# Norms staged through DRAM and applied to the sums, longer lags in the layer passes, six slots in the bucket pass

## The edit

The norm is no longer per edge. In layer 0 ScalarE copies, for each chunk, the table's 12 columns for its nodes (16 types x 12) into `norms_on`, three groups ahead; SyncE stores them to `norms_table` in DRAM. In every layer SyncE fetches a group's norms with two DMAs, each of which repeats them over 64 partitions, and VectorE multiplies the sums by them while it moves them out of PSUM, in place of ScalarE's copy. `hot` is a plain one-hot. Types are no longer turned, and nothing is looked up by TensorE. Rings of three become rings of five; `hot` is made two groups ahead, `nodes` runs two groups behind `sums`, the window four, its addition five. Bucket counts are accumulated in PSUM, the starting counts of each group are kept by ScalarE, and a group's places are taken in two steps. In the message pass `turn` is two groups ahead and `hidden` one. The bucket pass has six slots and makes its one-hots two groups ahead; its groups are rounded up to 726.

```diff
-SITER = 3
+SITER = 6
+AHEAD = 3
-                link(dve, nc.vector.tensor_scalar(key[:, :], tmp_i, float(HALF - CW // 2), 1.0, ALU.mult, ALU.add))
+                link(dve, nc.vector.tensor_scalar(key[:, :], etf[:, :], float(CW), 1.0, ALU.mult, ALU.add))
...
-        def norm_pass():
...
+                    def store_norms(i, s):
+                        n = i * SLOTS + s
+                        sp.wait_ge(norms_staged, n + 1)
+                        sp.dma_start(norms_table[bass.ds(n, 1)].rearrange("o r u -> (o r) u"), norms_on[:, s]
+                                     ).then_inc(norms_out[s], 16)
+
+                    def fetch_norms(i, s):
+                        n = i * SLOTS + s
+                        if fill:
+                            sp.wait_ge(norms_out[s], i * 16 + 16)
+                            nc.sync.sem_inc(sp_go, 1)
+                        at_least(sp, sums_ready, n - SLOTS + 1)
+                        nc.sync.sem_inc(sp_go, 1)
+                        for h in range(2):
+                            r = slice(h * (R // 2), (h + 1) * (R // 2))
+                            frm = norms_table[bass.ds(n, 1), r, :] if first_round else norms_round[r, :].unsqueeze(0)
+                            sp.dma_start(norm_in[h * D:(h + 1) * D, s].rearrange("p r c n -> p r (c n)"),
+                                         frm.to_broadcast([D, R // 2, U])).then_inc(norms_in[s], 16)
...
                         for s in range(SLOTS):
+                            if fill and not (last and s + AHEAD >= SLOTS):
+                                store_norms(*step(i, s, AHEAD))
                             if not first:
                                 sp.wait_ge(gathered[s], i * (16 * C))
                             sp.dma_start(idx_ring[:, s, :], idx[:, columns(i, s)]).then_inc(idx_ready[s], 16)
+                            fetch_norms(i, s)
...
-                        at_least(pe, window_added, n)
+                        pe.wait_ge(window_added, n + 1)
...
                         if rank:
+                            at_least(pe, place_taken, n)
...
+                            ins.then_inc(ranks_made, 1)
+                            pe.wait_ge(begun_ready, n + 1)
+                            nc.tensor.matmul(bank(COUNTS, BK), ones[0:1, :], begun_at[0:1, TRIPLE[s], :],
+                                             start=True, stop=False)
...
-                            if not (first and s < 1):
-                                nodes(*step(i, s, -1))
                             if not (first and s < 2):
-                                gather_window(*step(i, s, -2))
+                                nodes(*step(i, s, -2))
+                            if not (first and s < 4):
+                                gather_window(*step(i, s, -4))
...
-                    def keep_sums(i, s):
...
+                    def stage_norms(i, s):
+                        n = i * SLOTS + s
+                        at_least(act, norms_out[s], i * 16)
+                        nc.scalar.sem_inc(act_go, 1)
+                        for c in range(C):
+                            node = act.value_load(chunk_base[0:1, bass.ds(n * C + c, 1)], min_val=0, max_val=NP - 1)
+                            ins = nc.scalar.copy(norms_on[:, s, c * CW:(c + 1) * CW], cnt[:, bass.ds(node, CW)])
+                        ins.then_inc(norms_staged, 1)
...
-                        at_least(dve, sums_made, n - 1)
-                        if look:
-                            dve.wait_ge(norm_step, 3 * n + 3)
+                        at_least(dve, sums_made, n - SLOTS + 1)
...
-                            ins = nc.vector.tensor_scalar(hot[:, TRIPLE[s], c, :], iota[:, 1:2 * HALF + 1], key[:, k],
-                                                          norm[:, k], ALU.is_equal, ALU.mult)
+                            ins = nc.vector.tensor_scalar(hot[:, s, c, :], iota[:, 1:2 * HALF + 1], key[:, k],
+                                                          None, ALU.is_equal)
...
+                    def norm_sums(i, s):
+                        n = i * SLOTS + s
+                        at = sums_bank[s] * BANK
+                        dve.wait_ge(sums_made, n + 1)
+                        dve.wait_ge(norms_in[s], i * 32 + 32)
+                        at_least(dve, nodes_made, n - SLOTS + 1)
+                        nc.vector.tensor_tensor(sums_sb[:, s], ps[:, at:at + C * HALF].rearrange(
+                            "p (c r n) -> p r c n", c=C, n=CW), norm_in[:, s], ALU.mult).then_inc(sums_ready, 1)
...
-                            if not (last and s + 1 >= SLOTS):
-                                ii, ss = step(i, s, 1)
-                                if look:
-                                    norm_of_group(dve, n + 1, ss, ii)
-                                make_hot(ii, ss)
-                            make_spread(i, s)
-                            if not (first and s < 1) and (count or rank):
-                                take_buckets(*step(i, s, -1))
+                            if not (last and s + 2 >= SLOTS):
+                                make_hot(*step(i, s, 2))
+                            if not (first and s < 1) and rank:
+                                take_ranks(*step(i, s, -1))
+                            if not first:
+                                add_window(*step(i, s, -5))
                             if not (last and s + 1 >= SLOTS) and (count or rank):
                                 make_buckets(*step(i, s, 1))
-                            if not (first and s < 2):
-                                add_window(*step(i, s, -2))
+                            norm_sums(i, s)
+                            make_spread(i, s)
+                            if not (first and s < 1) and rank:
+                                take_places(*step(i, s, -1))
...
         def message_pass(windowed):
...
-                            hidden(i, s)
+                            if not (last and s + 1 >= SLOTS):
+                                hidden(*step(i, s, 1))
+                            if not (last and s + 2 >= SLOTS):
+                                turn(*step(i, s, 2))
                             if windowed:
                                 spread_window(i, s)
-                            if not (last and s + 1 >= SLOTS):
-                                turn(*step(i, s, 1))
                             filt(i, s)
...
         def bucket_pass():
...
-                            if s + 1 < SITER:
-                                place_onehot(i, s + 1)
-                            elif not last:
-                                place_onehot(i + 1, 0)
+                            if not (last and s + 2 >= SITER):
+                                place_onehot(i + (s + 2) // SITER, (s + 2) % SITER)
...
-        window_rounds(norm_pass)
+        fetch((chunk_base, dst_idx[0:1, :]))
```

More of the change, by code:

```diff
@@ L40 @@
 TRIPLE = (0, 1, 0, 1, 2)
[L41 to L43 removed]
+RING = SLOTS * C * 2 * HALF
+SIDE = C * BK + (SLOTS * C * BK + 1) // 2 + 3 * BK
+AHEAD = 3
+assert NSG - NG - 2 <= P and ZR * DM + SIDE <= TILES * D and BK * C <= BANK and BK <= P and P * C >= NG
 assert NG * GE == E and ITERS * SLOTS == NG and NB * GB == NK and QG * C == GB and BLOCKS * BT == TILES
@@ L161, in gnn_program @@
         at += PAIRS * P
[L162 to L168, removed]
+        hid_t = ring[:, at:at + 3 * PAIRS * P].rearrange("p (b e) -> p b e", b=3)
+        at += 3 * PAIRS * P
+        assert at <= TILES * D and RING + SLOTS * W <= TILES * D and SITER * C * P <= TILES * D
+        nodes_sb = sb("nodes_sb", [U, SLOTS, D])
+        spread = x_rows[0:U, RING:RING + SLOTS * W].rearrange("u (b w) -> u b w", b=SLOTS)
+        x_flat = x1[:, :, :].rearrange("p t d -> p (t d)")
+        side = x_flat[:, ZR * DM:ZR * DM + SIDE]
+        norms_on = side[0:R, 0:SLOTS * U].rearrange("r (s u) -> r s u", s=SLOTS)
         place = side[:, 0:C * BK].rearrange("p (c b) -> p c b", c=C)
-        bucket_b = side[:, C * BK:C * BK + 3 * C * BK // 2].bitcast(BF16).rearrange("p (s c b) -> p s c b", s=3, c=C)
-        hid_t = side[:, 0:PAIRS * P]
+        begun_at = side[:, SIDE - 3 * BK:SIDE].rearrange("p (b k) -> p b k", b=3)
+        bucket_b = side[:, C * BK:SIDE - 3 * BK].bitcast(BF16)[:, 0:SLOTS * C * BK].rearrange(
+            "p (s c b) -> p s c b", s=SLOTS, c=C)
         attr_flat = loc_or_attr[:, 0:SLOTS * C * D]
@@ L224, in gnn_program @@
         types_ready = psem("types_ready")
-        types_turned = psem("types_turned")
-        types_t_ready = psem("types_t_ready")
-        norms_made = psem("norms_made")
+        norms_out = [psem(f"norms_out{s}") for s in range(SLOTS)]
+        norms_in = [psem(f"norms_in{s}") for s in range(SLOTS)]
         onehot_made = psem("onehot_made")
-        norm_step = psem("norm_step")
-        hi_made = psem("hi_made")
+        norms_staged = psem("norms_staged")
+        begun_ready = psem("begun_ready")
+        place_taken = psem("place_taken")
```

(145 more changed lines are left out.)

192 lines of the change are left out of this document (61 added, 131 removed).

## The program it belongs to

```python
# x: (12500, 64); src, dst, edge_type: (400000,); edge_attr: (400000, 64); f32
h = relu(layernorm(x))
for l in range(3):                                   # R = 16 relations
    m = einsum('nd,rdh->rnh', h, W[l])[edge_type, src]
    seg = dst * 16 + edge_type
    norm = 1.0 / maximum(segment_sum(1, seg), 1.0)   # by node and type
    h = segment_sum(m * norm[seg], dst) + h @ Wroot[l] + b[l]
    if l < 2: h = relu(h)
x = x + h
g = relu(layernorm(x))
f = silu(edge_attr @ Wf1.T + bf1) @ Wf2.T + bf2
y = g + segment_sum(f * (g @ Wl.T + bl)[dst], src)
out = x + layernorm(y) * gamma + beta
```

## Where the time went without the edit

| What | Value |
|---|---|
| Median of 3 runs | 23,959.92 us |
| Profiled execution | 23,942.44 us, span 23,940.6 us |
| TensorE busy, at a mean granted clock of 0.639 | 14,196.0 us (59%) |
| VectorE busy | 9,762.5 us (41%) |
| ScalarE busy | 2,780.5 us (12%) |
| GpSimd busy | 12,085.8 us (50%) |
| L690, gathers of the layers, 9375 of them | 9,034.3 us, 964 ns each |
| L613, look-up of norms in layer 0 | 1,494.2 us |
| L604, types turned in layer 0 | 437.5 us |

### Its profile

How to read it: one execution, slowest core, us unless ns; L and a number is a source line. 1 busy time by engine, 2 the same in 40 slices (tenths; PEclk the granted TensorE clock), 3 DMA queues, 4 the chain that set the end, 5 groups by cost and what they waited for, 6 DMA issues and landing times. The chain is left out here.

```text
span 23940.6 us, 383475 instructions
## 1 busy us (share of the span) xinstructions
PE 14196.0 (59%) x112674; PEld 11809.4 (49%) x112675; DVE 9762.5 (41%) x27990; ACT 2780.5 (12%) x6312; POOL 12085.8 (50%) x12517
## 2 busy tenths in 40 slices
PE   3378888888854444444446666666655555554576
PEld 1167777777744444444435555555544334343455
DVE  5644444444433333333346666666611111111266
ACT  0011111111110000000000000000011111111100
POOL 0055555555545555555546666666455555565300
PEclk5555555555556666666667777777666666666799
DMA  1000000000011111111121111111122222222232
GB/s 34 0 19 19 19 19 19 19 19 19 19 23 20 20 20 20 20 21 21 20 73 21 21 21 21 21 21 21 25 63 65 65 65 65 64 65 64 72 91 82
DMA packets 1690225, 834.23 MB, mean 35 GB/s; under 512 B 1182464, under 2 KB 1487488, under 8 KB 1687549
## 3 DMA queue, kind: packets, MB, share of 16 engines
q0 software_dynamic: 401280, 428.31, 7.8%
q1 hardware_dynamic: 1288859, 404.89, 7.3%
HBM read 664.94 MB, written 160.65 MB: 34 GB/s over the span
## 5 line engine op out<-in xcount | busy, mean ns | idle before, releaser
L690 POOL DMA_INDIRECT rows<-h_table,idx_ring x9375 | 9034.3, 964 | 7986.3 <-issue 3195.0
L955 POOL DMA_INDIRECT bucketed<-xn,slot_ring x3125 | 3040.7, 973 | 2276.4 <-DVE xn L1068 1341.2
L706 PE MATMUL ps<-xn,rows 128*64 128x96 f32 x37500 | 3311.5, 357 | 195.2 <-DMA rows<-h_table,idx_ring 152.8
L822 DVE TENSOR_SCALAR xn<-iota,shift 60x64 f32<-60x64 f32 x1875 | 488.7, 261 | 6879.4 <-issue 2530.0
L716 PE MATMUL ps<-wpair,xn 128*60 128x64 f32 x30000 | 3176.9, 288 | 41.4 <-issue 40.4
L815 DVE TENSOR_SCALAR xn<-iota,key,norm 128x192 f32<-128x192 f32 x9375 | 2987.0, 384 | 405.4 <-remote 175.2
L716 PEld LDWEIGHTS ps<-wpair,xn 128*60 128x60 f32 x30000 | 3015.6, 198 | 117.5 <-issue 43.8
L706 PEld LDWEIGHTS ps<-xn,rows 128*64 128x64 f32 x37500 | 2795.9, 215 | 508.2 <-issue 352.9
L743 PE MATMUL ps<-xn,ones_b 128*128 128x98 bf16 x6250 | 692.9, 266 | 2706.2 <-issue 1472.1
L779 ACT COPY xn<-ps 128x480 f32<-128x480 f32 x1875 | 1048.3, 559 | 8575.0 <-PE ps L706 5998.2
L743 PEld LDWEIGHTS ps<-xn,ones_b 128*128 128x128 bf16 x6250 | 505.9, 131 | 2795.1 <-issue 2787.0
(11 more groups left out here) (207 smaller groups left out, 14523.9 us busy)
## 6 DMA issues: line engine op xcount, KB each, us to landing
rows<-h_table,idx_ring POOLq DMA_INDIRECT x9375
loc_or_attr<-bucketed SPq DMA_DIRECT2D x723, 162.5 KB, 2.2
loc_or_attr<-in_edge_attr_dram SPq DMA_DIRECT2D x625, 160.0 KB
xn<-in_dst_dram SPq DMA_DIRECT2D x625, 96.0 KB
bucketed<-xn,slot_ring POOLq DMA_INDIRECT x3125
xn<-in_dst_dram SPq DMA_DIRECT2D x625, 64.0 KB
idx_ring<-idx SPq DMA_DIRECT2D x1875, 2.5 KB
loc_or_attr<-wxh_table SPq DMA_DIRECT2D x1250, 16.0 KB
```

The source lines that it names most:

```text
L690: nc.gpsimd.indirect_dma_start(out=rows[:, s, c, :], out_offset=None, in_=htab, in_offset=bass.IndirectOffsetOnAxis(ap=idx_ring[:, s, c:c ...
L706: ins = nc.tensor.matmul(ps[h * D:(h + 1) * D, at:at + HALF], rows[:, s, c, :], hot[:, TRIPLE[s], c, h * HALF:(h + 1) * HALF], start=True, ...
L822: nc.vector.tensor_scalar(spread[:, TRIPLE[s], :], iota[0:U, 0:W], shift[:, bass.ds(n, 1)], None, ALU.is_equal).then_inc(spread_ready, 1)
L955: nc.gpsimd.indirect_dma_start(out=bucketed, in_=msgs[:, s, c, :], in_offset=None, out_offset=bass.IndirectOffsetOnAxis(ap=slot_ring[:, s, ...
```

## On the chip

The edit cost 21.3% of the run time.

The changed kernel takes 29,063.26 us (median of 8 runs, 29,051.28 to 29,095.83) against 23,958.73 us before (median of 8 runs): a ratio of 1.2132, 95% interval 1.2118 to 1.2145. It is 5,105 us slower.

A forecast was written before the change was run, and what follows sets the result against it. The prediction took late-landing gathered rows, near 8 us a group, as the bound, with layer 0 held by TensorE. Gains of 470, 190 and 220 us, about 880 off 23,960, gave 23,050 us, range 21,000 to 23,750.

The forecast's parts named there:

- the 470 us: Layer 0: with look-up and type transposes off TensorE and norm arithmetic off VectorE, 0.75 us x 625 groups = 470 us gained.
- the 8.1 of the forecast: Layer 0: a group falls by 0.75 us from 8.85 us to the gathers' rate, near 8 us.
- The strongest way to the slower side: All three layers: 1024 norm packets a group don't hide, adding 1.2 us a group, 2,300 us in 1875 groups; slower 0.10.
- the likeliest case: All three layers: 1024 norm packets a group hide, as about 1,300 do in the message pass; 23,050 us; faster 0.87.
- The slower case: Whole kernel: unhidden norm packets add 2,300 us, less the 700 won, giving 25,500 us; slower 0.10.
- Layers 1 and 2 and the message pass: These three passes: looser chains may win 0.1 us a group each, 190 us.
- rows that land late: Layer 1: gathered rows land late, five groups in flight, so TensorE idles over 10 us at once.
- fixed 8 us for 640 rows: Layers 1, 2 and message pass: a shared rate near 8 us a 640-edge group, which more lag doesn't raise.
- The bucket pass: Bucket pass waits on loads; six slots bring 1.87 us a group near TensorE's 1.31, to 1.55: 220 us saved.

## Afterwards

### Why the prediction was wrong

**The main cause: a new wait put the gathers in line.** In layer 0 of the changed kernel SyncE waits for ScalarE to stage the norms of the group three ahead, stores them, and only then fetches the row indices of the present group. ScalarE stages them only behind a node copy that follows the sums of the group before. So each gather starts after the sums of the group before it, and a group takes 18.18 us where it took 8.85; over 625 groups that is 5,830 us, against 5,105 us measured for the whole kernel, whose other passes gained some 670 us. With the store alone moved from SyncE to ScalarE, layer 0 took 9.03 us a group and the kernel 23,635 us, 3.2% faster than before on the same chip. With the indices put ahead of the store it took 12.20 us a group. With norms staged four groups ahead in place of three it stayed at 18.20.

**Layer 0 was forecast to gain 470 us; this step failed, and by its sign.** The prediction counted what leaves TensorE and VectorE (look-up, transposes, norm arithmetic). That part held: TensorE's busy time in layer 0 fell from 7.1 to 3.8 us a group. It put the new waits at nothing: it didn't follow the three in-order engines that the norms now pass through. Each wait of the new chain looks harmless, since norms are asked for three groups early; but an engine that waits early also holds back what stands behind the wait. The Trainium skill (PSUM — Partial Sum Buffer, Engine vs sequencer instructions) says that the queues of ScalarE, VectorE and GpSimd are strictly first in, first out. The trace agrees for ScalarE: the staging started at 4015.00, behind the node copy at 4014.21, though it needed nothing from it; and SyncE, which that section doesn't name, behaved in the same way: its fetch of indices at 4018.77 came behind the store at 4018.28.

**Without the ring the 470 us were not there either.** With the store moved to ScalarE, TensorE had 4.0 us of work a group in layer 0, and a group still took 9.03 us, not the 8.1 of the forecast. (How long layer 0 of the kernel before takes on that chip was not recorded.) GpSimd's gathers before, and with ScalarE's store, show what changed:

```profile
4009.94 0.95 POOL L690 DMA_INDIRECT rows<-h_table,idx_ring  x1 [2.90 <-PE ps L706]
...
4018.76 0.95 POOL L690 DMA_INDIRECT rows<-h_table,idx_ring  x1 [2.87 <-PE ps L706]
```

```profile
4010.35 1.28 POOL L649 DMA_INDIRECT rows<-h_table,idx_ring  x1 [9.98 <-DMA idx_ring<-idx]
...
4038.45 1.02 POOL L649 DMA_INDIRECT rows<-h_table,idx_ring  x1 [9.34 <-DMA idx_ring<-idx]
```

Before, GpSimd issued five gathers and then waited nearly 3 us for TensorE's sums, group by group. With TensorE relieved and the lags longer it issued fifteen back to back (between 3,000 and 4,200 us 24 of its 46 unbroken series were of fifteen; before, all 135 were of five), while the other engines hardly moved (last section), and then waited over 9 us for indices: 28.1 us for three groups. So GpSimd did wait for TensorE before, as the prediction had it, but what took the place of that wait was no quicker. How the 9.03 us divide between that slowing and the new work of the norms no run shows.

**The strongest way to the slower side was named wrongly.** It was the cost of the norms' packets, 1024 a group, at 1.2 us a group in all layers. The count was wrong: with the fetches of norms in all layers SyncE's queue carried 1,589,273 packets against 1,288,859 before, 160 more a group over 1875 groups, and as many when a fetch brought one type only. With one type of eight fetched, an eighth of the bytes in as many packets, the kernel with ScalarE's store took 107 us less of 23,635. So the traffic is nearly hidden, as the likeliest case had it, and the slower result came from a mechanism that the prediction didn't have at all. The slower case was put at 25,500 us and the range reached up to 23,750, so nothing in it stood for a serial ring. (Two slips in its sums change nothing here: 23,960 less 880 is 23,080 and not 23,050, and the slower case takes off 700 us of gains where 880 were counted.)

**Layers 1 and 2 and the message pass: the sum right by luck, the reason wrong.** They were to win 0.1 us a group each, 190 us. From first to last issue layer 1 won 220 us and the message pass 54, and layer 2 lost 83: 190 us together, of parts that miss. The prediction read a gather issued from 8801 us and used near 8841 as rows that land late. But windows of 2 us in layer 1 of the kernel before (columns: busy of PE, PEld, DVE, ACT, POOL, clock, DMA share, GB/s) show the opposite:

```profile
8808.00:8810.00 2.00, 0.00 (x0) 0.00 (x0) 0.00 (x0) 0.00 (x0) 1.69 (x2) 0.50 0.17 33
8810.00:8812.00 2.00, 0.00 (x0) 0.00 (x0) 0.00 (x0) 0.00 (x0) 1.39 (x2) 0.50 0.14 24
8812.00:8814.00 2.00, 0.00 (x0) 0.00 (x0) 0.00 (x0) 0.00 (x0) 1.45 (x2) 0.50 0.13 27
8814.00:8816.00 2.00, 0.37 (x5) 0.38 (x5) 0.96 (x4) 0.21 (x1) 0.00 (x0) 0.50 0.10 16
8816.00:8818.00 2.00, 2.00 (x26) 1.87 (x23) 1.71 (x7) 0.00 (x0) 0.00 (x0) 0.50 0.04 1
```

The DMA engines move data while GpSimd issues and stop 2 us after it stops, so there is no backlog. And the other three engines are the ones that stand still, until GpSimd pauses. The gather of 8801.36 is used near 8841 because GpSimd runs four groups ahead of the sums. It issued two groups' gathers in 12.4 us (8801.36 to 8813.76) and then waited 5.0 us for TensorE's sums, while the DMA engines' share fell to 0.04, so no fixed 8 us for 640 rows set this pace. In layer 0 of the changed kernel the last of five gathers ended its issue at 4009.13 and the sums began at 4010.71: rows land in 1.6 us. The Trainium skill (Perfetto Trace Analysis, DMA Instruction — SWDGE (GPSIMD)) says that the profiler's end of such an instruction is when its descriptors have been generated and not when the data has moved; the 1.6 us fit that. With rows a quarter as long little changed (23,753 against 23,635 us, on two chips). With three gathers of five, all else kept, the layers fell to 5.70, 5.21 and 5.37 us a group and the kernel to 17,994 us. So what holds layers 1 and 2 at 8 us a group goes with the number of gathers that GpSimd issues (or of rows: both were cut together, and TensorE's clock rose with it). That it is what the other engines can't do beside the issues is argued from the timelines and not tested by itself; the message pass, whose five issues a group are scatters, was in no experiment.

**The bucket pass: mechanism right, size off.** It waited on its loads, and six slots and one-hots two groups ahead were to bring it near TensorE's 1.31 us, to 1.55 us a group, and save 220 us. They saved 476 us (1,326 to 850). VectorE's waits for loads fell from 424 us to 27.5, and TensorE is now busy without a gap, at 1.17 us a group. The mis-sized term is the 1.31 us, which is the time from the start of the first of a group's ten matmuls to the end of the tenth. Each lasts 0.28 us and they overlap, so by estimate they start (1.31 - 0.28) / 9 = 0.11 us apart, and ten of them take 1.14 us when the next group's follow at once. The slots and the one-hots were not changed apart from each other.

### What to carry to other kernels

Before a transfer with a wait is put into an engine's stream, write down for each engine in order what stands behind that wait, and follow the chain until it leaves the group: if it comes back to the group before, the passes run one after the other, however many groups ahead the data is asked for. Let the engine that makes the data issue its store, so that no other has to wait for it. In a profile such a ring shows as several engines that each wait once a group, for most of the group (here 12 to 16 of 18 us). And count a DMA's packets in a trace before pricing them: 1024 were priced here, and 160 went out.

### What the runs showed that I had not expected

While GpSimd issues several groups' indirect DMAs back to back, the other engines crawl. The timeline of the kernel with ScalarE's store, in layer 0:

```profile
4018.18 0.94 POOL L649 DMA_INDIRECT rows<-h_table,idx_ring  x1 [0.30 <-issue]
...
4019.39 0.32 PE L665 MATMUL ps<-xn,rows 128*64 128x96 f32 x1 [0.29 <-issue]
...
4021.65 0.32 PE L665 MATMUL ps<-xn,rows 128*64 128x96 f32 x1 [1.94 <-issue]
...
4023.81 0.32 PE L665 MATMUL ps<-xn,rows 128*64 128x96 f32 x1 [1.84 <-issue]
...
4026.65 0.20 ACT L738 COPY x<-wide 16x12 f32 x1 [5.48 <-issue]
...
4032.28 0.94 PE L665 MATMUL ps<-xn,rows 128*64 128x96 f32 x8 [0.40 <-issue]
4032.30 0.66 DVE L803 TENSOR_TENSOR loc_or_attr<-ps,norm 128x480 f32<-128x480 f32 x1 [20.89 <-remote]
```

The matmuls of one group, which wait for nothing between them, come 2.1 us apart, and ScalarE's copies 5 us apart instead of 0.7; the twenty matmuls take nearly 15 us (4018.38 to 4033.22), where they take 1.9 at the same half clock elsewhere. GpSimd had been issuing since 4010.35 and stopped at 4029.1; 3 us later all run at full pace. In this burst it begins 6 to 9 us in. Where the engines are held up inside the chip, and whether it is the issuing itself that does it, no run here shows.
